# Four staging tiles, moved weight loads and new slot positions in a two-layer attention kernel

### What does this kernel compute?

```python
# layer 0 (heads of 64)
n = _layer_norm(x, ln1_g, ln1_b)
x = x + _attention(n, n, a1_wq, a1_wk, a1_wv, a1_wo, a1_bo)
n = _layer_norm(x, ln2_g, ln2_b)
x = x + _attention(n, context, a2_wq, a2_wk, a2_wv, a2_wo, a2_bo)
x = _geglu_ff(_layer_norm(x, ln3_g, ln3_b), ff_w1, ff_b1, ff_w2, ff_b2) + x
# layer 1 (heads of 8)
probs_t = softmax(q @ k_t * scale); text_out = probs_t @ v_t
qsem = _l2norm(probs_t @ text_ehs); sem = qsem @ _l2norm(ip_ehs)
probs_ip = softmax(q @ k_ip * scale + 0.5 * sem) * spatial_mask
out = (text_out + probs_ip @ v_ip) @ W_out + b_out + x
```

### What was edited?

- Setup: four staging tiles (one in `SE`, three in `later`) instead of two; the next loads are issued ahead of the copies, and the small constant loads after the first four pieces. The remainder of the second query half goes through a third temporary tile in `vc_slice`. ScalarE's wait for copies in setup is gone. The remainder strips are subtracted by VectorE (one) and GpSimd (the other).
- The memsets of `kx` move to GpSimd and that of `qk` to the start.
- `hT` now lies in `later[:, 0, :]`, and `lt` is a tile of its own.
- The 14 later pieces start at slot 0, one every second slot, instead of slot -8, one every slot. `w_o[0]` is loaded at slot -2, the other plain weights at slot 1, both after the slices of their slot; the first `wo` waits for the former alone, the first unit of the second attention for the rest.
- `wo` is issued ahead of `probs_v` in TensorE's slot.
- The last 32 rows of `W_out` lie in a zeroed tile of 128 rows, and the matmul takes all 128 rows instead of 32.
- Slots of `ff`, `q1`, `k1` and `vip` move by one to three.

```diff
-    FF_SLOT = [55, 55, 55, 55, 55, 68, 68, 68, 68, 68]
-    Q1_SLOT = [62, 74]
+    FF_SLOT = [56, 56, 56, 56, 56, 68, 68, 68, 68, 68]
+    Q1_SLOT = [62, 73]
...
-    LATER_SLOT, SPLIT_LAG, COPY_LAG = -8, 2, 3
+    LATER_SLOT, PLAIN_SLOT, SPLIT_LAG, COPY_LAG = 0, -2, 2, 3
...
-    VIP_SLOT = 55
-    K1_SLOT = (54, 58)
+    VIP_SLOT = 58
+    K1_SLOT = (52, 58)
...
-        hT = sb("hT", [128, F, HT])
...
-        lt = hT[:, 0:2, :].rearrange("p a b -> p (a b)")[:, 0:HB * C].rearrange("p (b c) -> p b c", c=C)
+        hT = later[:, 0, :].rearrange("p (t n) -> p t n", t=F)
+        lt = sb("lt", [128, HB, C])
...
-                    (rest_of(w), TEMP[0], None, INNER, [copied_to(q[:, :, 2, :], TEMP[0], 128)])]
+                    (rest_of(w), TEMP[2 - 2 * a], None, INNER, [copied_to(q[:, :, 2, :], TEMP[2 - 2 * a], 128)])]
...
-        stage = [SE[:, 0:3, :].rearrange("p a b -> p (a b)"), qk[:, :, :, :].rearrange("p a i b -> p (a i b)")]
+        stage = [SE[:, 0:3, :].rearrange("p a b -> p (a b)")] + [later[:, i, :] for i in range(3)]
...
-                for i, (parts, _, _, n, _) in enumerate(SPLITS + [((), None, None, 0, ())] * 2):
-                    if i >= 2:
-                        sp.wait_ge(stage_used, i - 1)
-                        for dst, src in SPLITS[i - 2][4]:
-                            sp.dma_start(dst, src.bitcast(fp32)).then_inc(copied, 16)
-                    for src, p0, p1 in parts:
-                        sp.dma_start(stage[i % 2][p0:p1, 0:n], src).then_inc(stage_in[i % 2], 16)
-                    if i == 1:
-                        for dst, src in EARLY:
-                            sp.dma_start(dst, src, allow_slow_non_contiguous=True).then_inc(early_in, 16)
+                for i in range(4):
+                    load(i)
+                for dst, src in EARLY:
+                    sp.dma_start(dst, src, allow_slow_non_contiguous=True).then_inc(early_in, 16)
+                for i in range(len(SPLITS)):
+                    sp.wait_ge(stage_used, i + 1)
+                    if i in RESTS:
+                        sp.wait_ge(low_used, RESTS.index(i) + 1)
+                    if i + 4 < len(SPLITS):
+                        load(i + 4)
+                    for dst, src in SPLITS[i][4]:
+                        sp.dma_start(dst, src.bitcast(fp32)).then_inc(copied, 16)
...
-                    if out_copies and copies:
-                        act.wait_ge(copied, 16 * copies)
...
-                nc.vector.memset(kx[0][:, :, :, :], 0.0)
-                nc.vector.memset(kx[1][:, :, :, :], 0.0)
+                nc.vector.memset(qk[:, :, :, :], 0.0)
...
-                        nc.vector.tensor_tensor(hi[3 * M:4 * M], s[3 * M:4 * M, 0:n], hi[3 * M:4 * M].bitcast(fp32),
-                                                ALU.subtract).then_inc(stage_used, 1)
...
+                for i in RESTS:
+                    hi, s, rows = SPLITS[i][1], stage[i % 4], slice(3 * M, 4 * M)
+                    pool.wait_ge(hi_done, i + 1)
+                    g.tensor_tensor(hi[rows], s[rows, 0:INNER], hi[rows].bitcast(fp32), ALU.subtract).then_inc(low_used, 1)
...
-        later_at = slots((LATER_SLOT + i, i) for i in range(len(LATER)))
+        later_at = slots((LATER_SLOT + 2 * i, i) for i in range(len(LATER)))
...
-                    if t == LATER_SLOT:
-                        for dst, src in PLAIN:
-                            sp.dma_start(dst, src, allow_slow_non_contiguous=True).then_inc(plain_in, 16)
                     for kind, i in slices_at(t):
                         load_slice(kind, i)
+                    if t == PLAIN_SLOT:
+                        sp.dma_start(PLAIN[0][0], PLAIN[0][1], allow_slow_non_contiguous=True).then_inc(wo_in, 16)
+                    if t == LATER_SLOT + 1:
+                        for dst, src in PLAIN[1:]:
+                            sp.dma_start(dst, src, allow_slow_non_contiguous=True).then_inc(plain_in, 16)
...
-                        last = mm(ps[:, 0:C], o1T[96:128, 128:256], small[96:128, :], start=False, stop=True)
+                        last = mm(ps[:, 0:C], o1T[:, 128:256], w_rest[:, :], start=False, stop=True)
...
                     if m == 0:
-                        pe.wait_ge(plain_in, 16 * len(PLAIN))
+                        pe.wait_ge(wo_in, 16)
+                    if m == U0:
+                        pe.wait_ge(plain_in, 16 * (len(PLAIN) - 1))
...
+                    if l0_at(t - OUT_LAG) is not None:
+                        wo(*l0_at(t - OUT_LAG)[1:])
                     if t - PV_LAG in UNIT_AT:
                         probs_v(UNIT_AT[t - PV_LAG])
-                    if l0_at(t - OUT_LAG) is not None:
-                        wo(*l0_at(t - OUT_LAG)[1:])
```

More of the change, by code:

```diff
@@ L87, in xattn_program @@
         w_out = sb("w_out", [128, C])
+        w_rest = sb("w_rest", [128, C])
         small = sb("small", [128, C])
@@ L163, in sem @@
             return ctx.enter_context(nc.semaphore(name))
-        stage_in = [sem("stage_in0"), sem("stage_in1")]
+        stage_in = [sem(f"stage_in{i}") for i in range(4)]
+        wo_in = sem("wo_in")
+        low_used = sem("low_used")
         stage_used = sem("stage_used")
@@ L172, in xattn_program @@
         early_in = sem("early_in")
-        TEMP = [q1st_full[:, 0:INNER], q1st_full[:, INNER:2 * INNER]]
+        TEMP = [q1st_full[:, 0:INNER], q1st_full[:, INNER:2 * INNER],
+                vc_slice[:, :, :, :, :].rearrange("p i c h n -> p (i c h n)")[:, 0:INNER]]
         def copied_to(split, term, n):
@@ L204, in xattn_program @@
         SPLITS = q0[0:1] + own_parts("L0_xattn_a1_wk", w_k0) + q0[1:2] + own_parts("L0_xattn_a1_wv", w_v0)
+        RESTS = [i for i, x in enumerate(SPLITS) if x[2] is None]
         LATER = context_parts("L0_xattn_a2_wk", kc_split, 128) + q_parts(1) + context_parts("L0_xattn_a2_wv", vc_split, 256)
@@ L219, in xattn_program @@
         PLAIN.append((w_out[:, :], D["L1_xattn_W_out"][0:128, :]))
-        PLAIN.append((small[96:128, :], D["L1_xattn_W_out"][128:C, :]))
+        PLAIN.append((w_rest[96:128, :], D["L1_xattn_W_out"][128:C, :]))
         for k in range(3):
@@ L231, in _, with load @@
             def _(sp):
-                for i, (parts, _, _, n, _) in enumerate(SPLITS + [((), None, None, 0, ())] * 2):
-                    if i >= 2:
-                        sp.wait_ge(stage_used, i - 1)
-                        for dst, src in SPLITS[i - 2][4]:
-                            sp.dma_start(dst, src.bitcast(fp32)).then_inc(copied, 16)
-                    for src, p0, p1 in parts:
-                        sp.dma_start(stage[i % 2][p0:p1, 0:n], src).then_inc(stage_in[i % 2], 16)
-                    if i == 1:
-                        for dst, src in EARLY:
-                            sp.dma_start(dst, src, allow_slow_non_contiguous=True).then_inc(early_in, 16)
+                def load(i):
+                    for src, p0, p1 in SPLITS[i][0]:
+                        sp.dma_start(stage[i % 4][p0:p1, 0:INNER], src).then_inc(stage_in[i % 4], 16)
+                for i in range(4):
[10 more added lines that the diff above has]
+                        sp.dma_start(dst, src.bitcast(fp32)).then_inc(copied, 16)
                 sp.wait_ge(early_in, 16 * len(EARLY))
@@ L246, in _ @@
             def _(act):
-                count, copies = [0, 0], 0
-                for i, (parts, hi, lo, n, out_copies) in enumerate(SPLITS):
-                    count[i % 2] += 16 * len(parts)
-                    if out_copies and copies:
-                        act.wait_ge(copied, 16 * copies)
-                    copies += len(out_copies)
-                    act.wait_ge(stage_in[i % 2], count[i % 2])
-                    nc.scalar.activation(hi, stage[i % 2][:, 0:n], mybir.ActivationFunctionType.Copy)\
+                count = [0, 0, 0, 0]
+                for i, (parts, hi, lo, n, _) in enumerate(SPLITS):
+                    count[i % 4] += 16 * len(parts)
+                    act.wait_ge(stage_in[i % 4], count[i % 4])
+                    nc.scalar.activation(hi, stage[i % 4][:, 0:n], mybir.ActivationFunctionType.Copy)\
                         .then_inc(hi_done, 1)
@@ L259, in _ @@
                 nc.vector.memset(gv[:, :, :, :], 1.0)
-                nc.vector.memset(kx[0][:, :, :, :], 0.0)
-                nc.vector.memset(kx[1][:, :, :, :], 0.0)
+                nc.vector.memset(qk[:, :, :, :], 0.0)
                 for i, (parts, hi, lo, n, _) in enumerate(SPLITS):
-                    s = stage[i % 2]
+                    s = stage[i % 4]
                     dve.wait_ge(hi_done, i + 1)
@@ L267, in _ @@
                     else:
-                        nc.vector.tensor_tensor(hi[M:2 * M], s[M:2 * M, 0:n], hi[M:2 * M].bitcast(fp32), ALU.subtract)
-                        nc.vector.tensor_tensor(hi[3 * M:4 * M], s[3 * M:4 * M, 0:n], hi[3 * M:4 * M].bitcast(fp32),
-                                                ALU.subtract).then_inc(stage_used, 1)
```

(11 more changed lines are left out.)

### What did one profiled run look like?

How to read it: one execution, slowest core, us unless ns; L and a number is a source line. 1 busy time by engine, 2 the same in 40 slices (tenths; PEclk the granted TensorE clock), 3 DMA queues, 4 the chain that set the end, 5 groups by cost and what they waited for, 6 DMA issues and landing times.

```text
span 3980.5 us, 88581 instructions
## 1 busy us (share of the span) xinstructions
PE 3739.4 (94%) x29632; PEld 3369.5 (85%) x29632; DVE 2467.3 (62%) x7790; ACT 2681.3 (67%) x8309; POOL 1335.4 (34%) x1655
## 2 busy tenths in 40 slices
PE   1799999999999999999999999999999999999988
PEld 0688888989888898888889888898888889888877
DVE  3546666675666667666665666666566665666645
ACT  1667767677676767767676776767667676776754
POOL 1224333243333424333332333324333342333323
PEclk9999999999999999999999999999999999999996
DMA  7341322313232231322314132231322213132220
GB/s 205 89 124 49 105 64 75 99 42 114 60 92 75 59 111 45 112 59 84 88 43 120 49 101 67 73 99 45 109 61 88 81 48 119 48 103 64 70 70 11
DMA packets 222441, 320.56 MB, mean 81 GB/s; under 512 B 31440, under 2 KB 179248, under 8 KB 222000
## 3 DMA queue, kind: packets, MB, share of 16 engines
q1 hardware_dynamic: 222000, 314.91, 27.1%
HBM read 275.18 MB, written 14.42 MB: 73 GB/s over the span
## 4 chain that ended last, share of the span: by engine, by line
PE 72%; DVE 10%; ACT 10%; issue 4%; POOL 2%; DMA 1%; SPq 0%; ACTq 0%; DVEq 0%
PE PS L714 10%; PE PW L694 9%; PE PV L750 8%; PE PT L736 8%; PE PG L572 6%; PE PG L564 4%; PE PG L547 4%; ACT SE L880 4%; PE PV L760 3%; PE PG L550 3%; PE PG L549 3%; PE PG L548 3%; PE PG L640 2%; ACT qk L806 2%; DVE sums L1088 2%
## 5 line engine op out<-in xcount | busy, mean ns | idle before, releaser
L1234 POOL TENSOR_TENSOR SE<-SE,rs 128x512 f32<-128x512 f32 (+1 forms) x640 | 557.7, 871 | 1913.9 <-DVE rs L1093 1913.9
L880 ACT ACTIVATE SE<-PS,mx 128x128 f32<-128x128 f32 (+2 forms) x3840 | 982.0, 346 | 208.2 <-DVE qq L1117 139.7
L1088 DVE TENSOR_REDUCE sums<-SE 128x4 f32<-128x512 f32 (+1 forms) x640 | 366.9, 573 | 462.6 <-ACT SE L880 459.1
L866 ACT ACTIVATE PTs<-PT 128x512 f32<-128x512 f32 (+2 forms) x960 | 575.4, 599 | 92.3 <-PE PT L736 72.3
L736 PE MATMUL PT<-ident,SE 128*128 128x128 f32 (+2 forms) x3840 | 590.9, 277 | 28.8 <-POOL SE L1234 28.6
L1077 DVE TENSOR_REDUCE mx<-PS 128x4 f32<-128x512 f32 (+2 forms) x960 | 502.5, 523 | 98.5 <-PE PS L714 82.8
L736 PEld LDWEIGHTS PT<-ident,SE 128*128 128x128 f32 (+2 forms) x3840 | 476.6, 146 | 50.9 <-POOL SE L1234 37.6
L694 PE MATMUL PW<-w_o,OTs 128*128 128x160 f32 x2560 | 505.9, 320 | 1.0 <-ACT OTs L858 1.0
L1226 POOL TENSOR_TENSOR n<-qq,p_half 128x4 f32<-128x4 f32 x320 | 323.5, 1011 | 456.7 <-DVE qq L1117 456.6
L694 PEld LDWEIGHTS PW<-w_o,OTs 128*128 128x128 f32 x2560 | 366.6, 190 | 75.8 <-issue 74.0
L750 PE MATMUL PV<-PTs,v_sb 128*64 128x128 f32 (+1 forms) x5120 | 425.8, 288 | 0.0
(11 more groups left out here) (200 smaller groups left out, 7869.0 us busy)
## 6 DMA issues: line engine op xcount, KB each, us to landing
q_slice<-q_split SPq DMA_DIRECT2D x640, 192.0 KB, 2.4
vc_slice<-vc_split SPq DMA_DIRECT2D x160, 512.0 KB, 3.6
kc_slice<-kc_split SPq DMA_DIRECT2D x160, 256.0 KB, 2.7
q1st<-q_hi SPq DMA_DIRECT2D x320, 32.0 KB, 1.9
k1st<-k_hi SPq DMA_DIRECT2D x160, 38.5 KB, 1.9
xres<-in_x_dram SPq DMA_DIRECT2D x32, 160.0 KB, 2.3
q1st<-q_lo SPq DMA_DIRECT2D x160, 32.0 KB, 1.9
out_dram<-x SPq DMA_DIRECT2D x64, 80.0 KB, 1.6
```

The source lines that it names most:

```text
L866: a_(PTs[0:J, place % 2, :], PT[0:J, :], ACT.Copy).then_inc(S["pts_done"], 1)
L880: last = a_(SE[:, place % 4, J * i:J * i + J], PS[place % 2][:, step * i:step * i + J], ACT.Exp, bias=mx[:, place % 2, i:i + 1])
L1088: v.tensor_reduce(sums[:, n % 2, :], SE[:, place % 4, 0:4 * J].rearrange("p (i j) -> p i j", j=J), AX, ALU.add)\
L1234: gp.tensor_tensor(e, e, rs[:, n % 2, :].unsqueeze(2).to_broadcast([128, 4, J]), ALU.mult)\
```

### How fast was the old version?

| what | value |
|---|---|
| median of 3 runs | 3989.46 us |
| the profiled execution's own time | 3982.39 us |
| span of the profiled execution | 3980.5 us |
| TensorE matmul / weight load busy | 94% / 85% |
| VectorE / ScalarE / GpSimd busy | 62% / 67% / 34% |
| chain of waits by engine | PE 72%, DVE 10%, ACT 10%, issue 4% |
| TensorE busy, 60 to 100 us | 8.88 of 40 us |
| TensorE busy, 100 to 200 us | 79.84 of 100 us |
| TensorE busy, 500 to 1500 us | 972.81 of 1000 us |

### Faster or slower?

Faster: a run takes 1.5% less time than it did.

The kernel after takes 3927.79 us (median of four runs, 3926.84 to 3929.00), against 3988.32 us before in the same comparison (four runs): ratio 0.985, 95% interval 0.9833 to 0.9867, so 60.5 us faster. The profiled execution took 3926.84 us, with a span of 3925.0 us.

A forecast was written before the change was run, and what follows sets the result against it. TensorE was taken to bound the steady part and DMA round trips the start. Sum: 3989 - 37 (start) - 6 (padded matmul) + 3 (`wo` first) = 3949 us, range 3922 to 3970 in eight of ten cases.

The forecast's parts named there:

- Little can come from the steady part.: Steady part: TensorE bounds the kernel, busy 973 of 1000 us, so little can be gained there.
- The padded matmul: 0.10 us a job, 6 us in all.: Steady part, second `y` matmul: with 128 rows it loses its extra 0.10 us, 64 times, 6 us gained.
- Setup ends at about 32 us instead of 43.4.: Start: with four loads ahead, setup ends at about 32 us instead of 43.4, estimated from bytes moved.
- First scores at about 47 us instead of 86.2.: Start: later pieces from slot 0 remove the queue ahead of unit 0; first scores 39 us earlier.
- Slot 12 at 101 us, 37 us gained, and nothing behind it would take it back.: Start: six copied pieces, about 9 us each, beside units 0 to 7; slot 12's exp gains 37 us, kept.
- `wo` first costs 3 us: TensorE's slot: ScalarE reads the output later, which may lengthen TensorE's wait for `qk`; 3 us lost.
- the strongest way to the other side: `wo` first delays ScalarE about 0.7 us; 80 more `qk` waits cost 56 us, ending about 4002 us; slower 0.04.
- The moved slots count as zero.: Slots moved by the change: counted as neither gain nor loss in the sum.

### Why the prediction held in sum, and which of its steps did not

The forecast was 3949 us (3922 to 3970), 40 us faster. The kernel measured 3927.8 us against 3988.3, 60.5 us faster. **The main causes of the measured outcome are two: the last 32 rows of `W_out` as a matmul over a zero-padded tile of 128 rows, which alone made the kernel before 29.9 us faster (3956.0 against 3985.9 us), and the start, about 24 us, of which some two thirds come from where the later weights are split (with these splits back at their old slots the kernel after took 3943.7 us, 15.9 us more).** The old order of `wo` and `probs_v` and the old slots, put back together, changed 2.8 us.

In what follows the 61st unit is the first of 14 steady groups of 60 units, the 901st the first behind them, and a clock fall is a stretch in which TensorE's granted clock is at the lower of its two levels (1.2 GHz instead of 2.4).

- *"Little can come from the steady part."* Failed. TensorE is busy 973 of 1000 us there and still 27.5 us came from 14 groups, 26.0 of them with the padded matmul alone. A busy share close to 100% tells that few waits are left, not that the matmuls run at their best pace: with the padded matmul alone, the busy time from 500 to 1500 us was 968.6 us instead of 972.8, with more matmuls recorded in it (7884 against 7829).
- *The padded matmul: 0.10 us a job, 6 us in all.* Right sign, and the term that was mis-sized most. The step compared the durations of the two matmuls of the output job `y`, 0.53 and 0.43 us. The cost shows from start to start instead: from the first `y` matmul to the following scores it took 0.83 us before and 0.54 us with the padded tile, and to the instruction behind those scores 1.80 and 1.40 us. Two of the four jobs in a group gain this; behind the other two a wait takes it up. Groups without a clock fall became 0.7 us shorter by the padding, 16 x 0.7 = 11 us in all. Most of the rest of the 29.9 us are clock falls, 12 before and one with the padded tile alone between 400 and 3700 us, at 1.5 us each in the groups before (237.5 against 236.0 us), some 16 us. Some 3 us are left, which nothing here takes apart. The prediction had no term for the clock in the steady part.
- *Setup ends at about 32 us instead of 43.4.* 34.6 us: near enough. The wait of 15.1 us for a remainder's load fell to 1.7 us. Yet it is worth little: with the new setup and the later pieces at their old slots, the 61st unit started only 2.6 us earlier than before (7.1 us earlier than with the padded matmul alone), and the chain of copies, which set the pace there, ended 4.4 us earlier.
- *First scores at about 47 us instead of 86.2.* 49.95 us, right.
- *Slot 12 at 101 us, 37 us gained, and nothing behind it would take it back.* This step failed. Slot 12's softmax came at 106.3 us, 31.5 us earlier than the 137.8 of before, and at the 61st unit 20.8 us were left. The copied pieces did keep their 9 us rhythm, 9.4 us each, but the chain began at 65.2 us and not at 47, because ScalarE serves the first piece at slot 2, behind the first units. It ended at 112.2 us, where before the last copied piece ran at 101.6 us; the remainder of `w_1`, whose load was issued at 116.0 us, right behind the last copies, followed at 124.2 us. While that chain ran, TensorE waited for ScalarE again (from 50 to 140 us 12.4 us for outputs, 8.8 for `qk`, 4.4 for transposed probabilities), and its granted clock was 0.50 from 100 to 110 us. The copies were taken out of the first unit's way and came back later: 36.2 us earlier at the first scores, 31.5 at slot 12, 21.7 at the tenth unit, 20.8 at the 61st.
- *`wo` first costs 3 us, with 56 us as the strongest way to the other side.* Neither happened: with the old order put back the kernel took 3928.9 us. TensorE's wait for `qk` did grow, from 26.6 to 30.6 us, and was 28.5 us with the old order.
- *The moved slots count as zero.* In time, yes: 3923.8 us with the q1 job back at its old slot, 3929.7 us with the other slots back. But the zero is a sum. The q1 projections at slot 73 fill a 0.97 us wait for the masked keys in each group, and groups without a clock fall got 0.6 us shorter by it; with all of order and slots back such groups took 235.4 us instead of 234.2. The falls, 14 against none in these two traces, took nearly all of the 16 us back.

So the range held, with two errors of opposite sign: the start was put 13 to 16 us too large, and the rest, forecast as 3 us faster, measured 37 to 40 us faster (60.5 less the start's 21 to 24). That it held is luck: with the start as forecast, the same steady gain would have given 3912 to 3915 us, below the range. Of the gain outside the start 7.2 us lie behind the 901st unit; with the padded matmul alone that end was 5.1 us shorter than before (278.1 against 283.2 us). What is shown is that the padded matmul gives 29.9 us and that falls of the clock become fewer with it (a mean granted clock of 0.985 to 0.987 in all five runs, against 0.977 to 0.983 in nine of the kernel before). It is not so in every setting: the kernel after has the padded matmul too and 14 falls. What decides on them is open: the falls stand behind short waits that the kernels with few falls have too, and no run here held the waits and changed the group's length alone.

The Trainium skill bears on the matmul: the page "TensorEngine Tiling (Array Packing)", section Key Properties, says "Mode switching requires drain", that is, going over to another division of the array waits until it is empty. The trace agrees in so far as the stretch around the 32-row matmul is 0.4 us longer, the neighbours included, and as the weight loads into and out of it start together with their matmul, where between two matmuls on 128 rows they start 0.13 us ahead; that a drain is all of the cost is not shown. The Trainium skill, page "TensorE: Matmul & The Clock Gate", section Why this matters for your kernels, gives a single matmul on 32 rows the same time as one on 128; here it took 0.346 us in the median against 0.299 us for the padded one, and the measurement decides.

### What carries over to other kernels?

A matmul on a part of the array's rows, alone among full ones, is a candidate for a zero-padded tile; judge it from start to start of its neighbours. Taking a chain of DMA round trips off the first unit's path pays less than the first unit gains where the chain then runs among the next units: here 36.2 us at the first scores were 21.7 us at the tenth unit, and the chain ended 10.6 us later than before. Look at where the last round trip lands, not where the first one starts. When a filled wait does not shorten the time, count the falls of the clock before concluding that the wait was free.

### What did the hardware show unexpectedly?

The steady part runs at the higher of TensorE's two levels (2.4 GHz) but falls to the lower (1.2 GHz) now and then, for 3.4 us, behind waits of 0.7 to 1.3 us. Before, the falls stood at two places of a group. The one at 2721.9 us, in TensorE's timeline:

```profile
2721.32 0.38 PE L722 MATMUL PS<-kbd,q1st 96*128 96x308 f32 x1 [0.97 <-POOL kbd L1244]
...
2722.66 0.41 PE L550 MATMUL PG<-nT,w_k_rem 128*128 128x256 f32 x1
```

and the stretches ahead of it and in it (us, then busy us of TensorE, its weight loads, VectorE, ScalarE, GpSimd; granted clock; DMA share; GB/s):

```profile
2718.50:2721.90 3.40, 2.12 (x18) 1.97 (x18) 3.25 (x13) 1.97 (x6) 1.97 (x3) 1.00 0.00 0
2721.90:2725.30 3.40, 3.40 (x21) 2.76 (x20) 1.87 (x9) 2.48 (x8) 2.39 (x3) 0.51 0.22 58
```

In the 3.40 us ahead of the fall TensorE had waited 0.31 and 0.97 us and been busy 2.12 us, and then it worked without a gap at half the clock. The other place stands behind a wait of 0.80 us for the context transposes (fall at 2790.2 us). With the padded matmul alone the first of these waits is still there in every group,

```profile
PE PS L724 <- POOL kbd L1246: 12.6, 13, 1.0
```

and no fall followed it in that trace; its one fall, at 2075.8 us, stands behind waits of 0.80 and 0.71 us at the other place. In the kernel after, where the wait for the masked keys is filled, most of the 14 falls stand at that other place too, and the rest behind a wait of 1.26 us for the probabilities on GpSimd. Falls before came three groups apart at 592.0, 1302.0, 2012.0 and 2721.9 us, then twice a group from 2721.9 us on in the pairs 2721.9 and 2790.2, 2960.9 and 3029.1, and so on. The Trainium skill, page "TensorE: Matmul & The Clock Gate", section HAM oscillation — how this bites in real kernels, describes a clock that falls again and again in a loop whose matmuls wait for a DMA, some 3 to 5 us each time. The trace agrees that it falls again and again, but here the waits ahead of the falls are 0.97 and 0.80 us, and the same waits stand in groups without a fall.
